# Double-buffered projection inputs and an earlier-fed last stage in a conditioned transformer block

**Trace summary.** One profiled execution on the slowest core, in us unless ns is written; L12 is line 12 of the kernel. 1 busy time (PEld: TensorE's weight loads), 2 busy tenths in 40 slices (PEclk: granted clock), 3 DMA queues, 4 the chain that ended last, 5 costly groups with the idle time before them and its releaser, 6 DMA issues. The chain is left out here.

```text
span 2430.9 us, 45550 instructions
## 1 busy us (share of the span) xinstructions
PE 2279.5 (94%) x14661; PEld 1705.3 (70%) x14725; DVE 1613.2 (66%) x2869; ACT 1251.8 (51%) x2202; POOL 1169.4 (48%) x705
## 2 busy tenths in 40 slices
PE   7599989969999999999999999679999999999999
PEld 1367766747777777777777777467787787877887
DVE  5456655559999999999999999455444444444443
ACT  2133333458888888888888898332111212112121
POOL 4233323179998999899989998010101010010100
PEclk8699999979999999999999999889999999999999
DMA  6278888999999999999999997342211111022110
GB/s 233 92 264 292 302 265 284 331 360 370 346 345 379 339 344 345 382 343 345 344 366 363 345 340 288 88 122 78 64 62 42 57 35 60 26 65 65 43 35 18
DMA packets 242874, 539.06 MB, mean 222 GB/s; under 512 B 29806, under 2 KB 83054, under 8 KB 242811
## 3 DMA queue, kind: packets, MB, share of 16 engines
q1 hardware_dynamic: 232312, 525.35, 60.3%
q10 hardware_dynamic: 10498, 12.94, 1.6%
HBM read 420.73 MB, written 117.47 MB: 221 GB/s over the span
## 5 line engine op out<-in xcount | busy, mean ns | idle before, releaser
L992 POOL TENSOR_TENSOR b_bias<-b_bias,b_mask 128x1024 f32<-128x1024 f32 x448 | 946.6, 2155 | 116.3 <-DMA b_mask<-mask_scratch 74.5
L1152 DVE CUSTOM_DVE_ANT_0 b_bias<-b_p_s,b_bias 128x1024 f32<-128x1024 f32 x512 | 620.0, 1211 | 29.1 <-POOL b_bias L992 18.1
L1090 ACT ACTIVATE b_prob<-b_bias,b_negmax 128x1024 f32<-128x1024 f32 x512 | 588.4, 1149 | 91.4 <-DVE b_negmax L1152 81.2
L1029 PEld LDWEIGHTS b_p_t<-k_ident,b_prob 128*128 128x128 f32 x4096 | 476.1, 141 | 179.9 <-issue 105.0
L1029 PE MATMUL b_p_t<-k_ident,b_prob 128*128 128x128 f32 x4096 | 588.7, 277 | 1.2 <-ACT b_probt L1099 1.1
L1161 DVE COPY b_probt<-b_p_t 128x512 f32<-128x512 f32 x512 | 352.7, 689 | 65.6 <-PE b_p_t L1029 64.4
L1500 ACT ACTIVATE f_act_f<-f_p_h,f_b 128x512 f32<-128x512 f32 x128 | 87.3, 686 | 581.1 <-PE f_p_h L1413 581.1
L1010 PE MATMUL b_p_s<-b_key,b_q 128*128 128x512 f32 x1024 | 366.2, 439 | 21.2 <-DMA b_q<-q_scratch 14.4
L1361 POOL TENSOR_TENSOR f_yb<-f_y,f_b 128x512 f32<-128x512 f32 x32 | 41.3, 1290 | 716.2 <-DVE f_y L1528 707.5
L1099 ACT ACTIVATE b_probt<-b_p_t 128x512 f32<-128x512 f32 x512 | 297.8, 582 | 7.8 <-PE b_p_t L1029 7.7
L1413 PE MATMUL f_p_h<-f_ht_hi,f_w 128*128 128x512 f32 x1024 | 266.9, 403 | 22.7 <-DVE f_act_f L1568 10.5
(11 more groups left out here) (197 smaller groups left out, 2749.1 us busy)
## 6 DMA issues: line engine op xcount, KB each, us to landing
b_bias<-in_fside_Bx16xSxS SPq DMA_DIRECT2D x512, 512.0 KB, 5.9
b_key<-k_scratch SPq DMA_DIRECT2D x64, 512.0 KB, 6.1
b_q<-q_scratch SPq DMA_DIRECT2D x64, 512.0 KB, 6.9
q_scratch<-a_out_hi SPq DMA_DIRECT2D x64, 256.0 KB, 2.4
q_scratch<-a_out_lo SPq DMA_DIRECT2D x64, 256.0 KB, 2.4
k_scratch<-a_out_hi SPq DMA_DIRECT2D x64, 256.0 KB, 3.9
k_scratch<-a_out_lo SPq DMA_DIRECT2D x64, 256.0 KB, 3.4
c_xin<-in_x SPq DMA_DIRECT2D x4, 2048.0 KB, 13.5
```

What stands on the lines that cost most here:

```text
L992: pool.tensor_tensor(bias[:, buf, :], bias[:, buf, :], mask[:, r, :], ALU.add).then_inc(masked, 1)
L1029: last = pe.transpose(bank[:, c * P:(c + 1) * P], prob[:, j % NPROB, kc * P:(kc + 1) * P], keep["ident"][:, :])
L1090: act.activation(prob[:, j % NPROB, :], bias[:, j % NBIAS, :], ACT.Exp, bias=negmax[:, h % 2, col:col + 1], scale=-1.0, accum_out=total[:, ...
L1152: dve.tensor_tensor_reduce(bias[:, j % NBIAS, :], p_s[j % 2][:, :], bias[:, j % NBIAS, :], -1.0, NO_KEY, ALU.add, ALU.min, negmax[:, h % 2 ...
```

**Timings so far.**

| | before |
|---|---|
| time, median of 3 runs | 2426.54 us (2424.44 to 2430.3) |
| time of the profiled execution | 2432.66 us |
| its span | 2430.9 us |
| PE busy | 2279.5 us (94%) |
| DVE busy | 1613.2 us (66%) |
| ACT busy | 1251.8 us (51%) |
| POOL busy | 1169.4 us (48%) |
| mean granted TensorE clock, share of full | 0.968 |
| DMA | 539.06 MB, mean 222 GB/s |

**Task.**

```python
x = hidden + strength * (((hidden @ basis) @ basis.T[:, :R]) @ resp_w.T + resp_b + safety_bias)   # (4, 1024, 512)
scale, shift = jnp.split((silu(sin_emb(timestep)) @ W_ada + b_ada)[:, None, :], 2, axis=-1)
x = ln(x) * (1.0 + scale) + shift
q, k, v = (x @ Wq + bq), (x @ Wk + bk), (x @ Wv + bv)          # 16 heads of 32
scores = einsum('bhqd,bhkd->bhqk', q / sqrt(32), k) + attention_bias   # bias (4, 16, 1024, 1024)
probs = softmax(where(src_mask, -inf, scores))
x = x + (einsum('bhqk,bhkd->bhqd', probs, v).reshape(4, 1024, 512) @ Wo + bo)
h = ln(x) * g2 + beta2
return x + gelu2(h @ W1 + b1) @ W2 + b2                         # 2048 hidden units; gelu2(a) = a * sigmoid(1.702 a)
```

**Modification.** Projections: `xm_hi` and `xm_lo` exist twice, chosen by the parity of the block; the low parts of block m+1 are made ahead of the last output of block m; the rings of q/k outputs have 8 slots (their unrounded copy 2), the value tiles 4; the loads of `cond` go out from ScalarE's queue, one for each of the blocks 2 to 7 and one for blocks 0 and 1 together; `Wo` is loaded whole and cut by GpSimd at the end of this stage into buffers that live until the last stage. Attention: at the end of its DMA program the first two context tiles are loaded. Last stage: two context buffers; no `Wo` to load and cut; other orders of loads; block 0 is normalized tile by tile, transposed by tile into the four banks `p_o`, VectorE makes `ht_f` and ScalarE `ht_hi`, and the first two feed-forward products take their parts as they come; `yb` shares a buffer with half of `ht_f`, with waits for it.

```diff
-RING = 4
+RING = 8
...
-        xm_hi = k.sb("xm_hi", [P, KC, TB], F32R)
-        xm_lo = k.sb("xm_lo", [P, KC, TB], F32R)
-        out_f = k.sb("out_f", [P, RING, TB])
+        xm_hi = [k.sb(f"xm_hi{i}", [P, KC, TB], F32R) for i in range(2)]
+        xm_lo = [k.sb(f"xm_lo{i}", [P, KC, TB], F32R) for i in range(2)]
+        out_f = k.sb("out_f", [P, 2, TB])
...
-        v = k.sb("v", [P, 2, D])
+        v = k.sb("v", [P, NT, D])
...
         def slots(eng, prologue, slot):
             prologue(0)
-            slot(0, False)
-            with eng.Fori(1, NBLK - 1) as m:
-                slot(m, False)
-            slot(NBLK - 1, True)
+            slot(0, 0, False)
+            with eng.Fori(0, NBLK // 2 - 2) as w:
+                slot(2 * w + 1, 1, False)
+                slot(2 * w + 2, 0, False)
+            for m in range(NBLK - 3, NBLK):
...
-                at_least(sp, xm_set, NT * n)
-                sp.dma_start(cond[:, :], scratch["cond"][b].partition_broadcast(P)).then_inc(cond_in, 16)
             def store_xo(n):
...
                     sp.wait_ge(v_set, NT * m + t + 1)
-                    sp.dma_start(v_blk[m, t], v[:, t % 2, :].rearrange("p (g c) -> p g c", g=KC)).then_inc(v_out[t % 2], 16)
-                if more:
-                    load_cond(m + 2, (m + 2) // 2)
+                    sp.dma_start(v_blk[m, t], v[:, t, :].rearrange("p (g c) -> p g c", g=KC)).then_inc(v_out[t], 16)
...
             load(0)
-            load_cond(0, 0)
+            sp.dma_start(cond[:, :], scratch["cond"][0].partition_broadcast(P)).then_inc(cond_in, 16)
...
             load(1)
-            load_cond(1, 0)
+            sp.dma_start(wo_raw[:, :, :], io["L1_cond_Wo"].rearrange("(c p) n -> p c n", p=P)).then_inc(wo_in, 16)
...
             def front(n):
-                pool.wait_ge(cond_in, 16 * (n + 1))
+                pool.wait_ge(cond_in, 16 * n if not isinstance(n, int) or n else 16)
...
                 front(m + 1)
+            pool.wait_ge(wo_in, 16)
+            pool.tensor_copy(keep["wo"][0][:, :, :], wo_raw[:, :, :]).then_inc(wo_hi, 1)
+            pool.wait_ge(wo_hi, 1)
+            pool.tensor_tensor(keep["wo"][1][:, :, :], wo_raw[:, :, :], keep["wo"][0][:, :, :].bitcast(F32), ALU.subtract).then_inc(wo_lo, 1)
...
+            def output(m, par, i):
+                high, low = xm_hi[par], xm_lo[par]
...
                     cols = slice((i - NQK) * P, (i - NQK + 1) * P)
-                    parts = [((xm_hi[:, c, cols], w_hi[:, c, :]), (xm_hi[:, c, cols], w_lo[:, c, :]), (xm_lo[:, c, cols], w_hi[:, c, :]))
+                    parts = [((high[:, c, cols], w_hi[:, c, :]), (high[:, c, cols], w_lo[:, c, :]), (low[:, c, cols], w_hi[:, c, :]))
...
-            def high(n, c):
+            def high(n, par, c):
                 act.wait_ge(xmt_ps, KC * n + c + 1)
-                at_least(act, out_ps, NOUT * n)
-                act.activation(xm_hi[:, c, :], xm_bank[c][:, :], ACT.Copy).then_inc(hi_set, 1)
+                at_least(act, out_ps, NOUT * (n - 1))
+                act.activation(xm_hi[par][:, c, :], xm_bank[c][:, :], ACT.Copy).then_inc(hi_set, 1)
             def front(n):
...
-            def slot(m, last):
+            def load_cond(n, b):
+                act.wait_ge(xm_set, NT * n)
+                act.dma_start(cond[:, :], scratch["cond"][b].partition_broadcast(P)).then_inc(cond_in, 16)
...
+                        at_least(act, qk_lo, NQK * m + i - 1)
...
                         bias = bias_qk[:, side, j:j + 1]
-                        act.activation(out_f[:, r, :], p_out[i % 3][:, :], ACT.Identity, bias=bias, scale=(scale, 1.0)[side])
...
                 if not last:
+                    if not (isinstance(m, int) and m == NBLK - 2):
+                        load_cond(m + 2, (m + 2) // 2)
                     for c in range(KC):
-                        high(m + 1, c)
+                        high(m + 1, 1 - par, c)
...
-            def low(n, c):
+            def low(n, par, c):
                 dve.wait_ge(hi_set, KC * n + c + 1)
-                dve.tensor_tensor(xm_lo[:, c, :], xm_bank[c][:, :], xm_hi[:, c, :].bitcast(F32), ALU.subtract).then_inc(lo_set, 1)
+                at_least(dve, out_ps, NOUT * (n - 1))
+                dve.tensor_tensor(xm_lo[par][:, c, :], xm_bank[c][:, :], xm_hi[par][:, c, :].bitcast(F32), ALU.subtract).then_inc(lo_set, 1)
...
-            def slot(m, last):
+            def slot(m, par, last):
                 for i in range(NOUT):
+                    if i == NOUT - 1 and not last:
+                        for c in range(KC):
+                            low(m + 1, 1 - par, c)
...
                         r = i % RING
-                        dve.tensor_tensor(out_lo[:, r, :], out_f[:, r, :], out_hi[:, r, :].bitcast(F32), ALU.subtract).then_inc(qk_lo, 1)
+                        dve.tensor_tensor(out_lo[:, r, :], out_f[:, i % 2, :], out_hi[:, r, :].bitcast(F32), ALU.subtract).then_inc(qk_lo, 1)
...
                         dve.wait_ge(out_ps, NOUT * m + i + 1)
-                        at_least(dve, v_out[t % 2], 16 * (NT // 2 * m + t // 2))
-                        dve.tensor_tensor(v[:, t % 2, :], p_out[i % 3][:, :], bias_v[:, :], ALU.add).then_inc(v_set, 1)
+                        at_least(dve, v_out[t], 16 * m)
+                        dve.tensor_tensor(v[:, t, :], p_out[i % 3][:, :], bias_v[:, :], ALU.add).then_inc(v_set, 1)
...
                         modulate(m + 1, i - 4)
-                if not last:
-                    for c in range(KC):
-                        low(m + 1, c)
...
                     group(b, i, False, False, False)
+            for i in range(2):
+                sp.wait_ge(ctx_out[i], 16 * HG * HG // 2)
+            for t in range(2):
+                load_context(sp, scratch, keep, 0, t)
...
+def load_context(sp, scratch, keep, n, t):
+    ctx_blk = scratch["ctx"].rearrange("(b g h) (f w d) (t q) -> b f w t h d g q", g=KC, h=HG, f=2, w=2, t=2)
+    for h in range(HG):
+        sp.dma_start(keep["cx"][t % 2][h * HD:(h + 1) * HD, :, :],
+                     ctx_blk[n // 2, n % 2, t // 2, t % 2, h]).then_inc(keep["cx_in"][t % 2], 16)
...
         k = Scope(nc, ctx, "f_")
...
+        wo, cx, cx_in = keep["wo"], keep["cx"], keep["cx_in"]
...
         y = k.sb("y", [P, NT, D])
-        yb = k.sb("yb", [P, D])
...
         ht_f = k.sb("ht_f", [P, 2, TB])
+        yb = ht_f[:, 1, :]
...
-        wo_v = io["L1_cond_Wo"].rearrange("(c p) n -> c p n", p=P)
...
         w2_v = io["L1_cond_W2"].rearrange("(f p) n -> f p n", p=P)
-        pieces = [(wo_v[c], wo, (c, slice(0, D))) for c in range(KC)]
-        pieces += [(w1_v[0, c], w1, (c, slice(0, D))) for c in range(KC)]
+        pieces = [(w1_v[0, c], w1, (c, slice(0, D))) for c in range(KC)]
...
             def load_cx(n, t):
-                at_least(sp, cx_set, NT * n + t)
-                for h in range(HG):
-                    sp.dma_start(cx[h * HD:(h + 1) * HD, :, :], ctx_blk[n // 2, n % 2, t // 2, t % 2, h]).then_inc(cx_in, 16)
+                at_least(sp, cx_set, NT * n + t - 1)
+                load_context(sp, scratch, keep, n, t)
...
-            def front(n):
+            def front(n, last):
                 load_y(n)
-                for t in range(NT):
+                for t in range(2, NT):
                     load_cx(n, t)
-                    if t >= 2:
-                        store_yb(n, t - 2)
+                    store_yb(n, t - 2)
                 for t in range(NT - 2, NT):
+                    if not last:
+                        load_cx(n + 1, t - 2)
...
-            load_pieces(0, KC)
-            load_cx(0, 0)
             load_y(0)
-            sp.dma_start(b1[:, 0, :], io["L1_cond_b1"].rearrange("(f p) -> p f", p=P)).then_inc(small_in, 16)
+            load_pieces(0, FIRST)
...
             sp.dma_start(beta2[:, :], io["L1_cond_beta2"].rearrange("(c p) -> p c", p=P)).then_inc(small_in, 16)
-            sp.dma_start(b2[:, :], io["L1_cond_b2"].partition_broadcast(P)).then_inc(small_in, 16)
-            for t in range(1, NT):
+            sp.dma_start(b1[:, 0, :], io["L1_cond_b1"].rearrange("(f p) -> p f", p=P)).then_inc(small_in, 16)
+            sp.dma_start(b2[:, :], io["L1_cond_b2"].partition_broadcast(P)).then_inc(b2_in, 16)
+            for t in range(2, NT):
                 load_cx(0, t)
-                load_pieces(KC + t - 1, KC + t)
-                if t >= 2:
-                    store_yb(0, t - 2)
+                load_pieces(FIRST + t - 2, FIRST + t - 1)
+                store_yb(0, t - 2)
             for t in range(NT - 2, NT):
+                load_cx(1, t - 2)
                 store_yb(0, t)
-            load_pieces(FIRST - 1, FIRST)
             for f in range(FC):
-                load_pieces(due[f - 1] if f else FIRST, due[f])
+                load_pieces(max(FIRST + 2, due[f - 1]) if f else FIRST + 2, max(FIRST + 2, due[f]))
...
                     load_y(1)
-                if f in (0, 2, 4, 6):
-                    load_cx(1, f // 2)
```

(129 more changed lines are left out.)

3 lines of the change are left out of this document (1 added, 2 removed).

**Effect.** The edit saved 2.5% of the run time.

| | before | after |
|---|---|---|
| time, median of 4 runs | 2425.62 us (2424.44 to 2430.3) | 2366.59 us (2364.07 to 2368.08) |
| ratio, 95% interval | | 0.9754 (0.9742 to 0.9767) |
| span of the profiled execution | 2430.9 us | 2363.9 us |
| mean granted clock | 0.968 | 0.981 |

The account below looks back on a forecast made before the run. It placed the change on TensorE's path, at projection block seams and the last stage's start: 14 + 4 + 14 = 32 us, 2426.5 - 32 = 2394.5 us. It predicted 2395 us, 2381 to 2411 us 8 times in 10.

Parts of the forecast that it names:

- The projections' waits, 14 us: Projection block seams: with two input buffers, TensorE's waits for high (10.2 us) and low parts (4.2 us) nearly all go.
- The clock, 4 us: Projections: pauses are followed by a lower clock; some 4 us of such losses over the stage should come back.
- The DMA engines would still keep up with shorter blocks: Projections: DMA engines are busy for 0.85 of the stretch shown, so blocks some 3 us shorter should still fit.
- The start of the last stage, 14 us: Last stage's start: four tiles' projection ends some 8 us earlier, some 6 us of later waits hidden; about 14 us go.
- The steady blocks of the last stage: Last stage after its start: the prediction named no gain here and gave it no term in the sum.
- The slower end, 2434 us: Shorter blocks hit the DMA engines, longer queue before attention's loads, late last-stage weights: 2434 us; slower by over 0.2%: 0.02.

**Why the prediction was wrong.**

It forecast 2395 us (2381 to 2411) and "faster", as a sum of 14 us for waits and 4 us for clock in the projections, and 14 us at the start of the last stage. Measured were 2366.59 against 2425.62 us, 59 us where 32 were forecast. The main cause of the outcome is that two engines no longer stop for a DMA ahead of work that TensorE needs: VectorE for the store of a value tile in the projections, where two value tiles put back in the changed kernel cost 34 us (2400.93 us), and ScalarE for the load of a context tile in the steady blocks of the last stage, where loading those tiles late again cost 19.9 us (2386.51 us). The first of these two prices is more than the change gained there, for the other parts of the change make two value tiles worse: the same projections took 376.9 us with them and 372.8 us in the kernel before. In the traces of before and after the projections gained 31.8 us and the steady blocks 15.1 us. The rest is the earlier start of the last stage, 15.9 us in the traces; no run changed that start alone.

Three steps failed: the waits in the projections were put down to the wrong buffers, the clock behind them was mis-sized (4 us forecast, some 13 us found), and the steady blocks of the last stage were put at nothing (15.1 us).

- **The projections' waits, 14 us, credited to the second input pair: wrong cause.** The waits on the parts did go, 10.2 and 4.2 us, while one on another operand grew by 3.6 us. More went that the profile had counted as busy time, some 6 us by estimate: the first output's products with the low parts started 0.60 us apart, as VectorE finished one part after the other, and four of them took 2.49 us, at full clock but for the last of them, where they take 1.11 us after the change. But they hung on the value tiles. In the kernel before VectorE idled 36.7 us over six blocks until stores of value tiles had landed, and the low parts came behind. With a single input pair put back (low parts last again) the kernel took 2373.85 us, only 7.3 us more than the changed one; with four value tiles alone in the kernel before it took 2403.34 us against 2422.42 us. The prediction read who released TensorE (the low parts) and stopped there; what released VectorE before them was one step further back. The page on PSUM of the Trainium skill ("PSUM — Partial Sum Buffer", section "Engine vs sequencer instructions") says that ScalarE's, VectorE's and GpSimd's queues are strictly first in, first out. By that rule a blocked value tile holds back low parts that are otherwise ready; the trace of the changed kernel with two value tiles agrees: the high parts were done at 256.0 us and VectorE started the low ones at 263.15 us.
- **The clock, 4 us: mis-sized.** TensorE ran at half clock for 26.7 us of the projections before, and not at all after; it was busy for 25.2 us of them, so some 13 us came back, by estimate. The other 6 us of the 19 us by which TensorE's busy time fell (347.15 to 328.05 us) fit the products that waited for their parts; the rest of the stage's 31.8 us is idle time that went. The profile before held the number: a granted clock of 0.96 over 335 us is 13 us below full speed, and the forecast counted on getting back only a part. The page "TensorE: Matmul & The Clock Gate" of the Trainium skill (section "Part 1: The HAM clock gate") says that the array's clock is set to 1.2 or 2.4 GHz by how busy TensorE was lately. The traces agree that it follows the pauses: between 115 and 450 us it was 0.94 with waits of up to 4.1 us at the seams, 0.96 with up to 2.6 us, 0.98 with up to 2.3 us, and 1.00 with none over 1.1 us.
- **The DMA engines would still keep up with shorter blocks: right.** Their busy share between 115 and 450 us rose from 0.82 to 0.88 and TensorE waited only 0.4 us for a DMA there; landings of value stores took 7.8 us in the median, against 3.1 us, unfelt with four tiles.
- **The start of the last stage, 14 us: right in mechanism and nearly in size.** The first wait fell by 7.7 us (7 forecast). The third context tile was indeed held up, behind a load whose issue took 4.03 us, and TensorE then waited 2.72 us for it. The end of the first two feed-forward products came 58.4 us after the attention's last matmul before and 38.9 us after, 19.5 us sooner; the next block's first transpose came 15.9 us sooner, so 3.6 us were given back inside the block. Most of that is the clock: between these two points it was 0.98 over 93.1 us before and 0.95 over 96.7 us after, which is some 3 us by estimate; waits for weights there were 7.1 and 7.2 us.
- **The steady blocks of the last stage: missed, 15.1 us.** The prediction left them out of the sum although the profile had 10.5 us of TensorE waiting for the activation there, six times. The change loads the next block's first two context tiles a block ahead, so ScalarE does not stop at them in front of a sigmoid. Loading them at the old place, with both buffers kept, brought back 12.8 us of waiting for the activation and made the stretch 17.4 us longer. This term was the second half of the miss.
- **The slower end, 2434 us, from a longer DMA queue ahead of the attention and late weights: none of it came.** No queue grew ahead of the attention (9.9 to 9.3 us from the last projection matmul to its first) and the cutting of `Wo` by GpSimd shows nowhere on TensorE's path.

The traces' difference is 67 us and the medians' 59; the profiled run of before was some 7 us above its median, and 3 us of the 67 lie ahead of the projections, where the change does nothing but add a load.

**What to carry to other kernels.**

Follow a wait back at least two steps: the engine that released TensorE may itself have been standing in an in-order queue behind an instruction that waited for a DMA. Count output buffers for each store by how late it can land at the worst moment (here a 1 MB load had just been issued ahead of it), and issue a load a block before the first instruction that shares an engine with critical work. When a wait goes, add what the clock cost behind it: read the granted clock over the whole stage, not one slice. Busy time of TensorE can hide waits too: where a group of products takes longer at full clock than the same group elsewhere, look at when its operands are finished.

**What the runs showed of the hardware that was not expected.**

- Waits can stand as busy time at full clock. With the low parts made last in the changed kernel, the profile lists 1.4 us of idle time before the products that read them, and the granted clock stayed at 1.00; yet the projections took 6.0 us longer, and the busy time of the q outputs' products with them rose from 35.2 to 39.8 us: in each block's first output they started 0.60 us apart.
- The clock fell behind short waits, too. At one block seam of the kernel before, the waits listed were 0.69 and 0.85 us, with four products spread over 2.49 us behind them, and the clock was 0.50 from 264.3 to 267.7 us. With the low parts made last in the changed kernel, four such products were spread over 1.97 us with no wait in front of them, and it stayed at 1.00.
- More buffers elsewhere did not help beside two value tiles. With two value tiles, rings of 8 and the `cond` load on ScalarE's queue, VectorE's waits on value stores were 45.8 us (8.3 us the longest) and the projections took 376.9 us; with rings of 4 and that load on SyncE's queue it was 36.0 us and 359.0 us. Which of the two differences does it was not separated.
- The issue of one small load by SyncE took 5.87 us before and 4.03 us after, each time the one issued right after the load of `b1` as columns, in whichever order the small loads stood.
